# Two-layer graph convolution: the products of the gathered rows go between the two halves of a batch

### What does this kernel compute?

```python
def gcn_conv(x, W, b, src, dst, n):
    h = x @ W
    deg = jnp.zeros((n,), h.dtype).at[dst].add(1.0) + 1.0
    dinv = jax.lax.rsqrt(deg)
    norm = dinv[src] * dinv[dst]
    agg = jax.ops.segment_sum(h[src] * norm[:, None], dst, num_segments=n)
    return agg + h * (dinv * dinv)[:, None] + b

# emb (18750, 64), W1 (64, 128), W2 (128, 64), edge_index (2, 300000), input (512, 200)
src, dst = edge_index[0], edge_index[1]
h = gcn_conv(emb, W1, b1, src, dst, NTOKEN)
nodes = gcn_conv(h, W2, b2, src, dst, NTOKEN)
out = nodes[input.reshape(-1)].reshape(b_, l_, NINP)
```

### Which lines change?

The call of `z_tiles(j)` moves from before the loop over the two halves to the top of its second pass. So the order on TensorE in batch j was: gathered rows, `gather(j+1)` of tiles 0 and 1, `scatter(j)` of tiles 0 and 1, the same for tiles 2 and 3. It becomes: `gather(j+1)` and `scatter(j)` of tiles 0 and 1, gathered rows, `gather(j+1)` and `scatter(j)` of tiles 2 and 3. No other engine's program is edited.

```diff
-                    z_tiles(j)
                     for h in range(2):
+                        if h:
+                            z_tiles(j)
 
                         pe.wait_ge(evac, 2 * layer * NB + 2 * j + h + 1 + FREE)
                         if j + 1 < NB:
```

### Where does the old version spend its time?

How to read it: one execution, slowest core, us unless ns; L and a number is a source line. 1 busy time by engine, 2 the same in 40 slices (tenths; PEclk the granted TensorE clock), 3 DMA queues, 4 the chain that set the end, 5 groups by cost and what they waited for, 6 DMA issues and landing times.

```text
span 3660.8 us, 75790 instructions
## 1 busy us (share of the span) xinstructions
PE 2674.3 (73%) x28220; PEld 2476.5 (68%) x28220; DVE 3039.8 (83%) x8683; ACT 1365.0 (37%) x3170; POOL 1784.3 (49%) x1615
## 2 busy tenths in 40 slices
PE   5999434442128899999999996999999999992000
PEld 4887223321127888999999996999999999992000
DVE  9999999999958899999999996998988889892000
ACT  4776211221034344444444442444444444440000
POOL 2000000000026665767766662776767777765776
PEclk9999665665559999999999998999999999996555
DMA  3000000000013333333433444333333333337310
GB/s 84 0 0 0 22 9 13 18 17 4 0 43 90 97 84 87 95 98 96 100 95 94 96 103 135 99 98 92 99 96 95 99 94 97 96 93 279 61 27 13
DMA packets 201121, 267.18 MB, mean 73 GB/s; under 512 B 97683, under 2 KB 110268, under 8 KB 200510
## 3 DMA queue, kind: packets, MB, share of 16 engines
q1 hardware_dynamic: 149660, 188.56, 17.0%
q0 software_dynamic: 51136, 74.26, 10.7%
HBM read 211.50 MB, written 52.14 MB: 72 GB/s over the span
## 4 chain that ended last, share of the span: by engine, by line
PE 50%; DVE 36%; POOL 7%; issue 3%; ACT 1%; DMA 1%; SPq 1%; POOLq 0%; DVEq 0%
PE ps L989 18%; PE ps L1054 18%; PE ps L871 9%; DVE oh L1560 7%; DVE keys L1287 7%; DVE keys L1288 7%; DVE keys L1465 4%; POOL out L739 3%; POOL arena L730 3%; PE ps L1020 2%; DVE zoh L1544 2%; PE ps L1025 1%; PE ps L937 1%; DVE arena L1471 1%; DVE keys L1320 1%
## 5 line engine op out<-in xcount | busy, mean ns | idle before, releaser
L684 POOL DMA_INDIRECT zring<-table,sidx x1298 | 1477.6, 1138 | 715.4 <-PE ps L1020 314.6
L830 ACT ACTIVATE steps_oh<-ps 128x384 bf16<-128x384 f32 x1912 | 936.9, 490 | 1265.2 <-PE ps L989 1262.4
L989 PE MATMUL ps<-arena,keys 128*128 128x192 bf16 x11472 | 1265.6, 247 | 50.0 <-DVE oh L1560 22.3
L1054 PE MATMUL ps<-steps_oh,oh 128*128 128x192 bf16 x11466 | 1267.6, 246 | 0.0
L989 PEld LDWEIGHTS ps<-arena,keys 128*128 128x128 bf16 x11472 | 978.0, 98 | 57.7 <-DVE oh L1560 28.5
L1560 DVE TENSOR_SCALAR oh<-io_h,dl 128x384 bf16<-128x384 int16 x3822 | 994.7, 320 | 18.1 <-PE ps L1054 17.9
L1054 PEld LDWEIGHTS ps<-steps_oh,oh 128*128 128x128 bf16 x11466 | 978.7, 98 | 5.5 <-issue 0.2
L1465 DVE TENSOR_SCALAR keys<-keys,lanes 128x1024 bf16<-128x1024 int16 x1434 | 613.0, 481 | 20.2 <-DMA keys<-srel 14.2
L639 POOL DMA_INDIRECT arena<-line,row_i x16 | 16.0, 1002 | 1030.4 <-DVEq L1351 1025.8
L937 PE MATMUL ps<-ident,keys 128*128 128x128 f32 x464 | 101.2, 411 | 321.2 <-DVE keys L1288 316.7
L937 PEld LDWEIGHTS ps<-ident,keys 128*128 128x128 f32 x464 | 92.7, 221 | 337.7 <-DVE keys L1288 332.9
(11 more groups left out here) (249 smaller groups left out, 1645.1 us busy)
## 6 DMA issues: line engine op xcount, KB each, us to landing
keys<-srel SPq DMA_DIRECT2D x478, 256.0 KB
out<-zring SPq DMA_DIRECT2D x1, 25600.0 KB, 72.8
zring<-table,sidx POOLq DMA_INDIRECT x1298
table<-arena SPq DMA_DIRECT2D x19, 384.0 KB, 2.8
table<-sgn_l SPq DMA_DIRECT2D x39, 144.0 KB
nodes<-arena SPq DMA_DIRECT2D x39, 96.0 KB
arena<-in_L_rec_edge_index SPq DMA_DIRECT2D x2, 1171.5 KB, 6.5
arena<-nodes,oidx POOLq DMA_INDIRECT x130
```

The lines of the kernel that those rows point to most:

```text
L684: pool.indirect_dma_start(out=zring[:, i % RING, :], out_offset=None, in_=rows_of, in_offset=bass.IndirectOffsetOnAxis(ap=sidx[:, col:col ...
L830: act.activation(grow[:, j % 2, h * 2 * ROW:(h + 1) * 2 * ROW], pg[h][:, 0:2 * ROW], ACT.Copy).then_inc(evac, 1)
L989: mm = pe.matmul(pg[t // 2][:, t % 2 * ROW:(t % 2 + 1) * ROW], s_oh[:, j // 2 % 2, k, e:e + P], xtab[:, (w * WIN + k) * ROW:(w * WIN + k + ...
L1054: mm = pe.matmul(sums(sl, k), dwin[:, j % 2, t, k * P:(k + 1) * P], grow[:, j % 2, t * ROW:(t + 1) * ROW], start=False, stop=(w == CELLS - ...
```

### What were the times without the change?

| | |
|---|---|
| median of 3 runs | 3663.14 us (3662.63 to 3665.39) |
| profiled execution | 3662.66 us, span 3660.8 us |
| TensorE (PE) busy | 2674.3 us, 73% |
| VectorE (DVE) busy | 3039.8 us, 83% |
| ScalarE (ACT) busy | 1365.0 us, 37% |
| GpSimd (POOL) busy | 1784.3 us, 49% |
| chain that ended last | PE 50%, DVE 36%, POOL 7% |

### What was predicted before the run?

The prediction took TensorE to bound the kernel where the change acts, with VectorE leading early in layer 0. Its terms summed to 0, with -1 to +2 us for the ends, giving 3663 us, between 3658 and 3668.

### What happened to the run time?

Run time stayed within half a per cent, up by 0.13%.

The kernel with the change took 3669.3 us (median of 32 runs, 3663.46 to 3674.43), the one before 3664.03 us (median of 32 runs, 3659.75 to 3668.16). The ratio is 1.0013, with a 95% interval from 1.0007 to 1.0018: about 5 us slower, small but clear of noise. The profiled execution took 3673.93 us, 11.3 us more than the profiled one before, so it shows the loss at about twice its usual size.

A forecast was written before the change was run, and what follows sets the result against it.

The forecast's parts named there:

- the likeliest case: Whole kernel: time changes by less than 0.2% either way, chance 0.88; faster or slower by more, 0.06 each.
- TensorE bounds the kernel: From 2500 to 3300 us TensorE is busy 791.25 of 800 us; early in layer 0 VectorE leads instead.
- The copies from PSUM have slack: Evacuations of both halves: near 0.8 us of slack stays for the second, the first is ready earlier; nothing won or lost.
- Rows fetched by DMA: From 1400 to 3300 us no longest TensorE wait at these products is for a gather; layer 0's start may save under 1 us.
- its wait for VectorE's one-hots: At gathered rows' products, 18.1 us in 45 waits; will be booked to the first gather (L989) and last as long.
- The ring: Ring of gathered rows: places come free about 1 us later, against 18 rows, over ten batches deep; no cost expected.
- tied only at the borders of a batch: TensorE waits for `d_ready` ahead of the batch, VectorE for `ymm`, raised by the batch's last scatter; no other tie.
- The change touches neither: At batch borders, the move leaves both ties of TensorE and VectorE alone, and removes and adds no product.
- The way to the other side: VectorE-led stretch: GpSimd's gathers and one-hots shift phase, 0.03 us in some 300 batches, 9 us, 3672 us; slower by over 0.2%: 0.06.

### Why the prediction missed

The forecast was no change, 3663 us, between 3658 and 3668 us, with a chance of 0.88 for a move of less than 0.2%. The kernel took 3669.3 us, 5 us or 0.13% more. The size of the move was inside the likeliest case, but the time lies 1.3 us above the range, and the cost is real.

The main cause: while the lists of edges per tile are still being prepared, in the first 64 of the 478 batches of layer 0, VectorE needs small fetches by indirect DMA for this work (rank rows and cell rows). GpSimd issues them in one program with the gathers that fill the 18-deep ring, and such a ring gather waits for the very products that were moved. Where one waits longer, the fetches behind it are late as well. VectorE waits for them (3.6 us before, 7.7 us after, from 1143 to 1280 us), finishes its one-hots later, and TensorE's gaps grow until its clock falls to half more often (6.8 us against 20.5 us in the profiled executions). With the products moved in these batches alone the kernel took 3670.2 us, with them moved everywhere else 3664.5 us. With the change whole and the fetches issued two ring gathers earlier it took 3659.6 us. The kernel before with the same earlier fetches took 3657.6 us, so the move costs 2 us where the fetches are early and 5 us where they are not. With nothing moved on TensorE and the fetches one ring gather later it took 3683.4 us. So late fetches are the cause of 3 of the 5 us or more; the other 2 us lie for the most part in the same batches, and their cause was not tested.

Point by point:

- TensorE bounds the kernel where it was said to (2500 to 3300 us), and loses nothing there. Right: it made 9448 products against 9444, and batches 65 to 477 of layer 0 and all of layer 1 took as long as before within 0.1 us. But this is not all of where the change acts: in the first 130 batches or so VectorE leads.
- The copies from PSUM have slack, so their order does not matter. Right: with the move in all but the first 64 batches the time was 3664.5 us, as before within the interval.
- Rows fetched by DMA were not what TensorE waited for at the products of gathered rows, and its wait for VectorE's one-hots would be booked to the first gather of the batch instead. Right: 47.0 us at the first gather after, from 1400 to 3300 us, and 47.1 us before over the four kinds of product that then came first in a batch.
- "The ring: its places come free about 1 us later, against a ring of 18 rows, over ten batches deep." This step failed. The ring protects the rows that it holds. It does not protect what stands behind a waiting ring gather in the same program of GpSimd: the fetches of rank rows and cell rows, placed so that they issue when the preparation is about to need them. In one instance the ring gather had to wait 1.4 us longer for its product, the fetch ten issues behind it went out 2.3 us later, and VectorE went from no wait to 1.23 us. The Trainium skill, page "TensorE: Matmul & The Clock Gate", section "Architectural detail: the array is 16× 32×32, not 1× 128×128", has GpSimd as strictly first in, first out for each of its cores. The trace agrees: that fetch issued at 1149.48 us, behind the ring gathers of 1146.93 and 1148.18 us that stand ahead of it in the program.
- VectorE and TensorE are tied only at the borders of a batch, and "The change touches neither". Right of these two ties themselves, and no proof: VectorE is tied to TensorE a third time, through GpSimd.
- The way to the other side was named in the right stretch, the one that VectorE leads, with 3672 us, but as a shift of phase of 0.03 us in each of some 300 batches. That price was not the mechanism, and VectorE leads in fewer batches. A row did bear on the loss: VectorE's waits in that stretch of the kernel before, which were not read, had the two fetches at 3.6 us already, so that path had no slack to give.
- The clock was not a term of the sum at all. With TensorE's longest gaps filled by idle products, the half clock in the stretch fell to 3.4 us and the time to 3666.1 us, so up to 3 of the 5 us came through the clock (up to, as the fill also took half clock that the kernel before has, 3.4 us against 6.8). These 3 us and the 3 us of the late fetches can be in part the same ones, as a late fetch opens a gap. In the profiled executions the excess is 9.7 us over batches 19 to 64. VectorE waits 4.1 us longer for the fetches there and 4.6 us longer for TensorE, which runs 13.7 us more at half clock.

Open: how the 5 us split exactly, as two executions with the same order of work in these batches differ by 3 us in them, and what makes the 2.0 us between the two kernels with early fetches (3659.6 and 3657.6 us).

### What carries over to other kernels?

When a product that frees a buffer is moved, follow the semaphore through the whole program of the engine that waits for it, not only to the next use of the buffer: a deep ring protects its own transfers, but everything that stands behind a waiting transfer in that engine's program can be late with it. Read the waits of every engine in the stretch where TensorE does not lead, since a wait of 1 us that is already there says that this path has no slack. And a fetch that others need on time is better issued a few places ahead of the last moment: with the preparation's fetches two places earlier the kernel before took 3657.6 us, 6 us less. When a repair is tried on the changed kernel, try it on the one before as well: of the 9.7 us that the earlier fetches gave the changed kernel, 6.2 us were a gain that the kernel before has too.

### What did the hardware show that was not expected?

- A small delay of VectorE can cost more than itself when it opens a gap on TensorE. The kernel before with its fetches one ring gather later waited 10.3 us more for them from 1143 to 1280 us than the kernel before (13.9 against 3.6) and about 2.6 us more in the 63 us ahead of that (19.5 against 16.9), and took 20 us longer.
- With the same order of work in the first 64 batches, one execution spent 6.8 us at half clock from 1143 to 1280 us and another 10.2 us, with batches 19 to 64 taking 128.2 and 131.2 us. In a stretch where TensorE is busy some 80% of the time, with gaps of 1 to 4 us, one profile does not fix what the clock costs.
- One more gather ahead of a fetch in GpSimd's program can be worth much more than the 1.3 us that it takes to issue, when it has a wait of its own: with the fetches one place later they went out up to 8 us later against TensorE's batches, and the kernel took 20 us longer.
